# A graph-convolution kernel with layer norm: strip ring of 8 slots instead of 3, strip 0 in pairs of pieces on one queue

**Profiler page.** One profiled execution on the slowest core, in us unless ns is written; L12 is line 12 of the kernel. 1 busy time (PEld: TensorE's weight loads), 2 busy tenths in 40 slices (PEclk: granted clock), 3 DMA queues, 4 the chain that ended last, 5 costly groups with the idle time before them and its releaser, 6 DMA issues.

```text
span 191.8 us, 2157 instructions
## 1 busy us (share of the span) xinstructions
PE 173.7 (91%) x780; PEld 140.6 (73%) x780; DVE 102.7 (54%) x216; ACT 51.1 (27%) x69; POOL 20.7 (11%) x40
## 2 busy tenths in 40 slices
PE   6799799999981999999999999999999999999920
PEld 6678588878851788777778888888888888888920
DVE  0788988479498233728207445364374264352330
ACT  2233442232413235645316111211221131110000
POOL 1221321122251000000000011011010110110110
PEclk9999999999997599999999999999999999999985
DMA  6999798877984500003002011312312203111100
GB/s 194 415 412 411 302 338 305 298 194 199 351 275 101 164 0 0 2 0 78 11 0 63 0 56 57 109 55 56 109 53 61 86 28 105 56 34 55 55 2 29
DMA packets 8826, 24.53 MB, mean 128 GB/s; under 512 B 1090, under 2 KB 1346, under 8 KB 8816
## 3 DMA queue, kind: packets, MB, share of 16 engines
q1 hardware_dynamic: 8384, 23.70, 36.9%
q10 hardware_dynamic: 432, 0.69, 1.1%
HBM read 20.21 MB, written 2.77 MB: 120 GB/s over the span
## 4 chain that ended last, share of the span: by engine, by line
PE 60%; DMA 14%; DVE 10%; issue 9%; ACT 1%; SPq 1%; POOL 1%; ACTq 0%; POOLq 0%; DVEq 0%
PE bank L547 18%; PE bank L548 18%; PE bank L549 18%; DMA AT<-in_adjt 14%; DVE w_lo L449 3%; PE bank L555 3%; PE bank L554 3%; DVE ring L397 2%; DVE S L397 1%; ACT w_hi L339 1%; DVE deg L414 1%; SPq L192 1%; DVE v_lo L424 1%; DVE stats L479 0%; DVE xs L476 0%
## 5 line engine op out<-in xcount | busy, mean ns | idle before, releaser
L547 PE MATMUL bank<-v_hi,w_hi 128*128 128x512 f32 (+2 forms) x230 | 89.7, 390 | 8.2 <-DVE w_lo L449 8.2
L548 PE MATMUL bank<-v_lo,w_hi 128*128 128x512 f32 (+2 forms) x230 | 89.3, 388 | 0.0
L549 PE MATMUL bank<-v_hi,w_lo 128*128 128x512 f32 (+2 forms) x230 | 89.2, 388 | 0.0
L547 PEld LDWEIGHTS bank<-v_hi,w_hi 128*128 128x128 f32 (+1 forms) x230 | 42.5, 185 | 19.2 <-issue 9.3
L549 PEld LDWEIGHTS bank<-v_hi,w_lo 128*128 128x128 f32 (+1 forms) x230 | 42.5, 185 | 10.0
L548 PEld LDWEIGHTS bank<-v_lo,w_hi 128*128 128x128 f32 (+1 forms) x230 | 42.5, 185 | 9.9
L356 ACT ACTIVATE w_hi<-AT 128x640 fp32r<-128x640 f32 (+1 forms) x22 | 15.7, 719 | 52.8 <-PE bank L555 29.3
L476 DVE TENSOR_TENSOR xs<-bank,xs 128x512 f32<-128x512 f32 (+1 forms) x12 | 7.8, 647 | 29.5 <-PE bank L555 29.5
L397 DVE SCALAR_TENSOR_TENSOR ring<-ring,AT 128x1024 f32<-128x1024 f32 (+3 forms) x13 | 14.0, 1086 | 12.8 <-DMA AT<-in_adjt 7.7
L471 DVE TENSOR_TENSOR w_lo<-AT,w_hi 128x640 fp32r<-128x640 f32 (+1 forms) x22 | 17.3, 792 | 6.2 <-ACT w_hi L356 6.2
L281 POOL TENSOR_TENSOR rstd<-veps,mhalf 128x1 f32<-128x1 f32 (+1 forms) x11 | 6.0, 549 | 118.7 <-DVE veps L491 118.7
(11 more groups left out here) (30 smaller groups left out, 73.4 us busy)
## 6 DMA issues: line engine op xcount, KB each, us to landing
ring<-in_adj SPq DMA_DIRECT2D x9, 677.0 KB, 6.3
AT<-in_adjt SPq DMA_DIRECT2D x9, 677.0 KB, 7.7
xs<-in_x SPq DMA_DIRECT2D x20, 256.0 KB, 5.2
out<-xs SPq DMA_DIRECT2D x10, 256.0 KB, 2.0
AT<-in_adjt ACTq DMA_DIRECT2D x2, 256.0 KB, 4.3
ring<-in_adj SPq DMA_DIRECT2D x2, 256.0 KB, 4.1
t_hi<-t_hi SPq DMA_DIRECT2D x2, 253.9 KB
ring<-in_adj SPq DMA_DIRECT2D x1, 338.5 KB
```

The costliest lines, as they stand in the source:

```text
L547: nc.tensor.matmul(dst, hi, v_hi[:, s, c0:c1], start=first, stop=False)
L548: nc.tensor.matmul(dst, hi, v_lo[:, s, c0:c1], start=False, stop=False)
L549: return nc.tensor.matmul(dst, lo, v_hi[:, s, c0:c1], start=False, stop=last)
```

**Timings so far.**

- Time, median of three runs: 193.61 us (192.02 to 194.47)
- Time of the profiled execution: 193.54 us
- Its span in the profile: 191.8 us
- Mean granted TensorE clock: 0.967
- TensorE matmuls busy: 173.7 us (91%) x780
- VectorE busy: 102.7 us (54%)
- ScalarE busy: 51.1 us (27%)
- DMA over the span: 24.53 MB, mean 128 GB/s

**Computes.**

```python
# x: (1354, 512) float32, adj: (1354, 1354) float32
S = (adj + adj.T) * 0.5 + I
deg = S.sum(1);  dinv = where(deg > 0, deg ** -0.5, 0)
y = (adj @ (dinv[:, None] * S * dinv[None, :])) @ x
out = layernorm(x + y)        # over the last axis, eps 1e-5
```

**Modification.** The ring has eight slots. Two are a tensor of their own; the other six (`ring_early`) take the addresses where u's parts `u_hi` and `u_lo` lie later. xs has five slots instead of three. Strip 0 is loaded in three pairs of pieces, adj and adjt in turn, all on SyncE's queue. The three strips loaded first, not two, are split in pieces of columns 0 to 255 and 256 to 1023; VectorE writes `w_lo` of strip 2 in its own round, and that of strip 3 and later ones behind the sums of the strip after. `dinvh` is dropped, with the factor 0.5 moved to x. `inverse` stands ahead of `x_low`, and TensorE waits for `w_lo` only ahead of the matmul that reads it. The left-out hunk drops the semaphore of `dinvh`.

```diff
@@ -23,8 +23,9 @@
     RW = N - SW
     EPS = 1e-5
     BIG = 1e38
-    NRING = 3
-    NX = 3
+    NRING = 8
+    NOWN = 2
+    NX = 5
     NSLOT = 3
     HW2 = 768
     KH = FULL // 2
@@ -52,7 +53,9 @@
         return m - G1
 
     def u_slot(m):
-        return NT + m if m < G1 else (0, 1, T)[m - G1]
+        return (0, 1, T)[m - G1]
+
+    EARLY = 3
 
     def chunks(d):
         return ((0, 512), (512, SW), (SW, N)) if d == 0 else ((0, SW), (SW, N))
@@ -63,7 +66,7 @@
 
 
     def pieces(k):
-        return ((0, 256), (256, SW)) if loaded(k) < 2 else ((0, SW),)
+        return ((0, 256), (256, SW)) if loaded(k) < EARLY else ((0, SW),)
 
     def w_count(k, piece):
 
@@ -77,17 +80,23 @@
         def sem(name):
             return ctx.enter_context(nc.semaphore(name))
 
-        ring = sb("ring", [P, NRING, N])
+        w_hi = sb("w_hi", [P, NSLOT * SW], f32r)
+        w_lo = sb("w_lo", [P, NSLOT * SW], f32r)
+        v_hi = sb("v_hi", [P, NT, D], f32r)
+        v_lo = sb("v_lo", [P, NT, D], f32r)
+
+
+        with nc.sbuf_tensor("ring_early", [P, NRING - NOWN, N], fp32) as ring_early:
+            pass
+        u_hi = sb("u_hi", [P, G1, D], f32r)
+        u_lo = sb("u_lo", [P, G1, D], f32r)
+        v_x = sb("v_x", [P, D], f32r)
+        xs = sb("xs", [P, NX, D])
+        ring_own = sb("ring_own", [P, NOWN, N])
         AT = sb("AT", [P, NT, N])
         S2 = sb("S2", [P, FULL, RW])
-        w_hi = sb("w_hi", [P, NSLOT * SW], f32r)
-        w_lo = sb("w_lo", [P, NSLOT * SW], f32r)
         t_hi = sb("t_hi", [P, N], f32r)
         t_lo = sb("t_lo", [P, N], f32r)
-        v_hi = sb("v_hi", [P, NT + G1, D], f32r)
-        v_lo = sb("v_lo", [P, NT + G1, D], f32r)
-        v_x = sb("v_x", [P, D], f32r)
-        xs = sb("xs", [P, NX, D])
         ident2 = sb("ident2", [P, P])
         sums = sb("sums", [P, NT, 3])
         sum01 = sb("sum01", [P, 1])
@@ -95,7 +104,6 @@
         positive = sb("positive", [P, NT])
         power = sb("power", [P, NT])
         dinv = sb("dinv", [P, NT])
-        dinvh = sb("dinvh", [P, NT])
         mhalf = sb("mhalf", [P, 1])
         stats = sb("stats", [P, 2, 6])
         mv = sb("mv", [P, 2, 2])
@@ -105,8 +113,8 @@
 
         a_here = [sem(f"a_here{d}") for d in range(NT)]
         at_here = [sem(f"at_here{d}") for d in range(NT)]
-        ca_here = [sem(f"ca_here{c}") for c in range(2)]
-        ct_here = [sem(f"ct_here{c}") for c in range(2)]
+        ca_here = [sem(f"ca_here{c}") for c in range(3)]
+        ct_here = [sem(f"ct_here{c}") for c in range(3)]
         x_here = [sem(f"x_here{e}") for e in range(NX)]
         res_here = [sem(f"res_here{e}") for e in range(NX)]
         fills = sem("fills")
...
@@ -158,7 +165,14 @@
             return len(range(e, NT, NX))
 
         def ring_strip(d, p, c0, c1):
-            return ring[:p, d % NRING, c0:c1]
+            r = d % NRING
+            return ring_own[:p, r, c0:c1] if r < NOWN else ring_early[:p, r - NOWN, c0:c1]
+
+
+        def u_part(hi, m):
+            if m < G1:
+                return (u_hi if hi else u_lo)[:, m, :]
+            return (v_hi if hi else v_lo)[:, u_slot(m), :]
 
 
 
@@ -192,9 +206,9 @@
                     sp.dma_start(dst[0:64, :], src[k * P:k * P + 64, :]).then_inc(done, 16)
                     sp.dma_start(dst[64:TAIL, :], src[k * P + 64:N, :]).then_inc(done, 16)
 
-            sp.dma_start(ring[:, 0, 0:512], adj[0:P, 0:512]).then_inc(ca_here[0], 16)
-            sp.dma_start(ring[:, 0, 512:SW], adj[0:P, 512:SW]).then_inc(ca_here[1], 16)
-            sp.dma_start(ring[:, 0, SW:N], adj[0:P, SW:N]).then_inc(a_here[0], 16)
+            for c, (c0, c1) in enumerate(chunks(0)):
+                sp.dma_start(ring_strip(0, P, c0, c1), adj[0:P, c0:c1]).then_inc(ca_here[c], 16)
+                sp.dma_start(AT[:, 0, c0:c1], adjt[0:P, c0:c1]).then_inc(ct_here[c], 16)
             load_x(0)
             for d in range(1, NT):
                 k = LOADS[d]
@@ -206,7 +220,7 @@
                     else:
                         sp.wait_ge(w_hi_done, w_count(j, len(pieces(j)) - 1))
                         sp.wait_ge(w_lo_done, w_count(j, len(pieces(j)) - 1))
-                load_rows(ring[:, d % NRING, :], adj, k, a_here[d])
+                load_rows(ring_strip(d, rows(k), 0, N), adj, k, a_here[d])
                 load_rows(AT[:, k, :], adjt, k, at_here[d])
                 load_x(d)
 
@@ -317,15 +331,11 @@
 
         @block.scalar
         def _(act):
-            act.dma_start(AT[:, 0, 0:512], adjt[0:P, 0:512]).then_inc(ct_here[0], 16)
-            act.dma_start(AT[:, 0, 512:SW], adjt[0:P, 512:SW]).then_inc(ct_here[1], 16)
-            act.dma_start(AT[:, 0, SW:N], adjt[0:P, SW:N]).then_inc(at_here[0], 16)
-
             def x_high(d):
                 k, e = LOADS[d], d % NX
                 p = rows(k)
                 act.wait_ge(x_here[e], 16 * (d // NX + 1))
-                nc.scalar.activation(v_hi[:p, k, :], xs[:p, e, :], ACT.Copy).then_inc(x_hi_done, 1)
+                nc.scalar.activation(v_hi[:p, k, :], xs[:p, e, :], ACT.Copy, scale=0.5).then_inc(x_hi_done, 1)
 
             def w_high(d):
                 k = LOADS[d]
@@ -347,8 +357,8 @@
             def u_high(m):
                 p = rows(m)
                 wait_u(act, m)
-                nc.scalar.activation(v_hi[:p, u_slot(m), :], u_bank(m)[:p, :], ACT.Copy,
-                                     scale=dinvh[:p, m:m + 1]).then_inc(u_hi_done, 1)
+                nc.scalar.activation(u_part(True, m)[:p, :], u_bank(m)[:p, :], ACT.Copy,
+                                     scale=dinv[:p, m:m + 1]).then_inc(u_hi_done, 1)
 
             def at_high(i, h):
                 m = rows(i)
@@ -358,7 +368,7 @@
             for d in range(NT):
                 x_high(d)
                 w_high(d)
-            act.wait_ge(dinvh_done, NT)
+            act.wait_ge(dinv_done, NT)
             for k in range(3):
                 w2_high(k)
             for m in range(G1):
@@ -387,7 +397,7 @@
                 p = rows(k)
                 dve.wait_ge(diag_done, d + 1)
                 for c, (c0, c1) in enumerate(chunks(d)):
-                    if d == 0 and c < 2:
+                    if d == 0:
                         dve.wait_ge(ca_here[c], 16)
                         dve.wait_ge(ct_here[c], 16)
                     else:
@@ -421,8 +431,8 @@
                 k, e = LOADS[d], d % NX
                 p = rows(k)
                 dve.wait_ge(x_hi_done, d + 1)
-                nc.vector.tensor_tensor(v_lo[:p, k, :], xs[:p, e, :], words(v_hi[:p, k, :]),
-                                        ALU.subtract).then_inc(x_lo_done, 1)
+                nc.vector.scalar_tensor_tensor(v_lo[:p, k, :], xs[:p, e, :], 0.5, words(v_hi[:p, k, :]),
+                                               ALU.mult, ALU.subtract).then_inc(x_lo_done, 1)
 
             def inverse(d):
                 k = LOADS[d]
@@ -431,9 +441,6 @@
                 dve.wait_ge(mask_done, d + 1)
                 nc.vector.tensor_scalar(dinv[:p, k:k + 1], power[:p, k:k + 1], BIG, positive[:p, k:k + 1],
                                         ALU.min, ALU.mult).then_inc(dinv_done, 1)
-                dve.wait_ge(dinv_done, d + 1)
-                nc.vector.tensor_scalar(dinvh[:p, k:k + 1], dinv[:p, k:k + 1], 0.5, None,
-                                        ALU.mult).then_inc(dinvh_done, 1)
 
             def w_low(d):
                 k = LOADS[d]
@@ -458,10 +465,10 @@
                                                ALU.subtract).then_inc(w2_lo_done, 1)
 
             def u_low(m):
-                p, s = rows(m), u_slot(m)
+                p = rows(m)
                 dve.wait_ge(u_hi_done, U_ORDER.index(m) + 1)
-                nc.vector.scalar_tensor_tensor(v_lo[:p, s, :], u_bank(m)[:p, :], dinvh[:p, m:m + 1],
-                                               words(v_hi[:p, s, :]), ALU.mult,
+                nc.vector.scalar_tensor_tensor(u_part(False, m)[:p, :], u_bank(m)[:p, :], dinv[:p, m:m + 1],
+                                               words(u_part(True, m)[:p, :]), ALU.mult,
                                                ALU.subtract).then_inc(u_lo_done, 1)
 
             def at_low(i, h):
@@ -496,14 +503,14 @@
             for d in range(NT):
                 form_s(d)
                 degree(d)
-                if d >= 3:
+                if d > EARLY:
                     w_low(d - 1)
+                inverse(d)
                 x_low(d)
-                inverse(d)
-                if d < 2:
+                if d < EARLY:
                     w_low(d)
             w_low(NT - 1)
-            dve.wait_ge(dinvh_done, NT)
+            dve.wait_ge(dinv_done, NT)
             for k in range(3):
                 w2_low(k)
             for m in range(G1):
@@ -543,10 +550,12 @@
                 for _ in range(n):
                     nc.tensor.matmul(bank[0][:, 0:P], ident2[:, :], ident2[:, :], start=True, stop=True)
 
-            def product(dst, hi, lo, s, first, last, c0=0, c1=D):
```

(25 more changed lines are left out.)

**After the run.** Faster: a run takes 4.0% less time than it did.

The changed kernel takes 185.05 us, the median of four runs (185.00 to 185.31), against 193.50 us for the kernel before (192.02 to 194.47). The ratio is 0.9597, 95% interval 0.9553 to 0.9641: faster by 4.0%. The profiled execution took 185.00 us at a span of 183.2 us, with a mean granted clock of 0.985 (0.967 before).

What follows compares the result with a forecast made beforehand. The prediction took TensorE to set the pace where the change acts. From 193.6 us it took 5.0 us of wait and 2.4 us of slow clock, giving 186.2 us, range 184.0 to 189.3.

Steps and rivals of the forecast that it cites:

- VectorE can then run at 4.4 us per strip, and the 5.0 us wait should go: First product, before strip 8: with early requests VectorE outpaces TensorE's 5.5 us per strip, removing the 5.0 us wait.
- a late start on one queue that brings a stall back at strip 8: Risk: strip 0 and x over 1 us late, stall at strip 3 or 8, about 190.5 us; within 2% had 0.08.
- 5.0 + 2.4 us: At strip 8: 5.0 us of TensorE's wait and about 1.7 + 0.7 us of slow clock behind it go.
- w_lo of strip 3 comes at about 28.5 us, a stall of 1.5 to 2 us, which gives the 1.41 us back: TensorE reaches strip 3 at 26.6 us and stalls, cancelling the 1.41 us wait removed before strip 2.
- The start is about even: Start: six issues in one queue land x later, but the first matmul no longer waits for w_lo; no net gain.
- 0.227 us from a window of 15 us: TensorE at full clock: 66 matmuls take 15.00 us, 0.227 us each, so a strip of 24 takes 5.5 us.
- The larger xs and the dropped dinvh are off the path: Behind the first product TensorE is continuously busy; these two parts of the change add nothing to the sum.

**Why the prediction was right, and where its sum was wrong.**

**The main cause is the ring depth, and the forecast named it.** With three slots SyncE asked for a strip only when w_lo, the low part that VectorE writes, of the strip three places earlier was there, and TensorE stood 5.05 us before strip 8 and then ran at the lower clock. At equal addresses the deep ring alone brought 190.26 us down to 183.83 us, 6.4 us; with the ring alone put back to three slots in the changed kernel the time rose from 185.05 to 190.84 us. The forecast was 186.2 us and the measured time 185.05 us. That it came so near was luck: two terms that it did not have, -2.3 us for the pace of the matmuls and +1.2 us for a wait that stayed, went opposite ways.

**"VectorE can then run at 4.4 us per strip, and the 5.0 us wait should go": the step that failed.** It took the requests for the only limit of the data and put nothing into the sum for the transfers themselves; a late start on one queue that brings a stall back at strip 8 stood only among its risks. Until then VectorE did better than 4.4 us: its writes of w_lo for strips 3 to 6 began 4.1 us apart. From 8 to 32 us the transfers ran at about 410 GB/s without a gap; while the strip of 74 rows was loaded they moved 221 GB/s (36 to 44 us) at a full busy share, and VectorE waited 1.35 us for the 74-row strip and 2.00 us for strip 8. So 1.24 us of the wait at strip 8 stayed. Most of that belongs to the start on one queue: with strip 0 alone put back on two queues 0.38 us stayed. On the slow stretch the Trainium skill, "SBUF — State Buffer", section "Door 1: The DMA port swizzle", says that a transfer to partitions 0 to 63 reaches only half of the ports, measured there at 196 GB/s for 1 MiB. The trace agrees in size, with 185 GB/s from 36 to 40 us. The 74-row strip is loaded as 64 and 10 rows; no run here loaded it in another way, so that cause is argued and not shown.

**"5.0 + 2.4 us" for the wait and the slow clock: the mechanism right, the size 1.2 us too large.** From the end of strip 7 to the first matmul behind strip 8 the gain was 6.64 - 0.46 = 6.2 us. The difference to 7.4 us is that remaining wait. The 2.4 us for the clock were well sized: from its first matmul to that of the next strip, strip 8 took 7.82 us before, where strip 4 took 5.58 us, 2.2 us more. The slow clock went entirely: granted clock 1.00 from 60 to 65 us, where it had been 0.50 behind the wait. The Trainium skill, "TensorE: Matmul & The Clock Gate", section "What's actually happening", names these same two levels, 1.2 and 2.4 GHz, and says that idleness lowers the clock; the trace agrees, since the low level came behind the 5.05 us in which TensorE stood.

**"w_lo of strip 3 comes at about 28.5 us, a stall of 1.5 to 2 us, which gives the 1.41 us back": right.** w_lo of strip 3 was ready at 29.0 us, the matmul started 1.96 us late, and the 1.87 us lead was back to -0.09 us behind it. Splitting the waits by product, so that only the third matmul waits for w_lo, could win little there: the wait moved from the first matmul to the third, so that two matmuls, 0.46 us, went ahead of it. No run shows it alone.

**"The start is about even": true of the first matmul, wrong for the rest.** The first matmul came 0.41 us earlier (9.65 against 10.06 us). But the six requests on one queue moved 314 GB/s between 4 and 8 us instead of about 405. VectorE began strip 1 0.68 us later than with two queues, which reached TensorE at the wait in strip 3, and another 0.9 us came at strip 8, which the transfers limit. With strip 0 alone put back on two queues the kernel took 183.38 us, 1.7 us less than with the whole change. A forecast of the start has to follow the whole stream and not only the first matmul.

**The pace of a matmul was taken as fixed, at 0.227 us from a window of 15 us.** That count of 66 takes in matmuls that only overlap the window; 64 started in it, 0.234 us each. Nor was the pace fixed: 32 matmuls took 7.46 us before and 7.33 us after at the same granted clock, and over the stretches without waits this gave 2.3 us that the forecast lacked. The kernel before with nothing but the addresses of its tensors changed ran at the new pace and took 190.26 us, ratio 0.9861 (0.9772 to 0.9950), while a second trace of the old layout on the same chip showed 7.46 us again. Moving all tensors up by 32 bytes left the pace at 7.33 us. So the layout is shown as a cause of the pace; what in it matters is not known.

**"The larger xs and the dropped dinvh are off the path": nothing speaks against it.** The ring of eight with three xs slots and with dinvh took 183.83 us; with five slots, without dinvh, with the new order and pieces and with strip 0 on two queues it was 183.38 us. Neither was run alone.

**What to carry to other kernels.**

A buffer ring whose loads wait for its last reader costs nothing until the engine behind it has used up its lead; look for the one long wait late in the stage, and count the slow clock behind it as part of its price. Once requests run ahead, check the sum again with the transfers as the limit: bytes over the rate that the trace shows, with slow shapes (here the 74-row strip) counted apart, and any loss at the start carried through to the end. And when tensors move in memory, time the move alone: here it was worth 1.4% (0.5 to 2.3%), where the diff had moved them only to make room for the ring.

**What the runs showed of the hardware.**

- The same matmuls, 128x128 by 128x512 at a granted clock of 1.00, came every 0.2331 us with one layout of the tensors and every 0.2291 us with another, in five traces of the new layout and two of the old. A shift of the new layout by 32 bytes, on another chip, left it at 0.2291 us. The size differs by product: in the first, strip 4 took 5.58 and 5.60 us with the old layout and 5.44 us with the new one.
- One queue with six requests for strip 0 moved 314 and 329 GB/s from 4 to 8 us in the two traces that have it, two queues with three each 403 to 409 GB/s in six traces; from 8 to 20 us all ran at 405 to 426 GB/s.
- In the changed kernel an issue on SyncE's queue took up to 5.76 us (the one at 27.29 us), where the first ones took 0.43 us. With the ring of eight alone, whose requests come a strip at a time behind the wait for one of three xs slots, none up to strip 9 took over 0.61 us, and strip 8 was there at 47.95 instead of 49.75 us. That run also has strip 0 on two queues, so that the two effects are not told apart; nothing shows that requests further ahead won time.
- The low clock behind a wait costs different amounts in different executions. Behind waits of 5.05, 4.92 and 4.95 us strip 8 took 7.82 and 8.03 us in the two traces of the kernel before, against 5.58 and 5.60 us for strip 4, and 6.91 against 5.44 us with the addresses alone changed: 2.2, 2.4 and 1.5 us. With a ring of three the times of one kernel spread widely (before: 189.7 to 195.1 us on one chip; ring put back: 188.8 to 192.8 us), with a ring of eight less (185.0 to 185.3, 183.6 to 184.3, 183.1 to 183.4, 183.7 to 184.8 us). That the clock behind the long wait makes this spread is likely and not shown.
- A low clock ahead of a wait cost nothing in the end. In two of the eight traces (ring put back to three; shift by 32 bytes) seven matmuls of strip 0 came 0.42 to 0.43 us apart instead of 0.23 us, at a granted clock of 0.66 and 0.65 from 12 to 16 us, and strip 1 began 1.3 to 1.5 us behind the kernel before. The next wait for VectorE took it up: where the matmul in strip 3 came 1.96 us late in the changed kernel, it came 0.53 us late with the ring put back.
